# A graph network's edge stage: order of additions, width of attribute products, steps of buffer release, place of 24 scattered tiles

**Trace summary.** How to read it: one execution, slowest core, us unless ns; L and a number is a source line. 1 busy time by engine, 2 the same in 40 slices (tenths; PEclk the granted TensorE clock), 3 DMA queues, 4 the chain that set the end, 5 groups by cost and what they waited for, 6 DMA issues and landing times. The chain is left out here.

```text
span 6457.0 us, 176322 instructions
## 1 busy us (share of the span) xinstructions
PE 4621.8 (72%) x66492; PEld 4227.4 (65%) x66492; DVE 3696.0 (57%) x6427; ACT 2580.7 (40%) x5151; POOL 2895.0 (45%) x2761
## 2 busy tenths in 40 slices
PE   4888888875777777736666676667666667666667
PEld 3777777865767676726666666666666666666667
DVE  7788888875555555544534544444453443544455
ACT  3445555543444444423433433333343333433343
POOL 2566666655554545453334433433443443333340
PEclk8999999987998989966777777777777777777777
DMA  4533333333444433323333333333343333333331
GB/s 87 129 85 78 76 75 76 74 71 102 114 115 104 100 81 85 73 74 95 101 85 97 103 96 91 101 108 84 98 107 84 98 98 88 103 95 104 84 94 51
DMA packets 509091, 591.36 MB, mean 92 GB/s; under 512 B 203666, under 2 KB 462721, under 8 KB 508278
## 3 DMA queue, kind: packets, MB, share of 16 engines
q1 hardware_dynamic: 423190, 479.51, 28.5%
q0 software_dynamic: 84032, 103.47, 6.8%
q10 hardware_dynamic: 1266, 0.31, 0.0%
HBM read 481.80 MB, written 101.17 MB: 90 GB/s over the span
## 5 line engine op out<-in xcount | busy, mean ns | idle before, releaser
L1581 POOL DMA_INDIRECT sorted_edges<-edge_rows,edge_index x1356 | 1319.4, 973 | 2144.7 <-ACT edge_rows L1695 1689.6
L1100 POOL DMA_INDIRECT conv_got<-parts_table,conv_index x1060 | 1240.2, 1170 | 877.8 <-PE conv_sums L1146 399.3
L1215 ACT CAST conv_rows<-conv_rows_ps 128x384 bf16<-128x384 f32 x2226 | 998.3, 458 | 1285.8 <-PE conv_rows_ps L1129 1040.7
L1129 PE MATMUL conv_rows_ps<-parts,conv_hot_t 128*128 128x192 bf16 x8268 | 1117.9, 258 | 435.6 <-ACT conv_rows L1215 227.1
L1662 PE MATMUL edge_sums<-edge_parts,edge_hot 128*128 128x64 bf16 (+1 forms) x15582 | 825.4, 219 | 816.1 <-issue 565.7
L1662 PEld LDWEIGHTS edge_sums<-edge_parts,edge_hot 128*128 128x128 bf16 x15582 | 723.3, 115 | 909.0 <-issue 686.8
L1146 PE MATMUL conv_sums<-conv_rows,conv_hot_d 128*128 128x193 bf16 (+1 forms) x8268 | 1109.1, 256 | 0.4 <-issue 0.4
L1129 PEld LDWEIGHTS conv_rows_ps<-parts,conv_hot_t 128*128 128x128 bf16 x8268 | 704.2, 102 | 567.9 <-ACT conv_rows L1215 283.7
L1836 DVE TENSOR_TENSOR edge_a_ps<-edge_a_ps,edge_edges 128x448 f32<-128x448 f32 x322 | 203.5, 632 | 1398.1 <-remote 974.4
L1641 PE MATMUL edge_a_ps<-parts,edge_hot_t 128*128 128x64 bf16 x15582 | 794.0, 218 | 116.5 <-issue 110.9
L1641 PEld LDWEIGHTS edge_a_ps<-parts,edge_hot_t 128*128 128x128 bf16 x15582 | 738.0, 116 | 151.6 <-issue 144.9
(11 more groups left out here) (206 smaller groups left out, 5579.7 us busy)
## 6 DMA issues: line engine op xcount, KB each, us to landing
edge_slot_row<-slot_rows SPq DMA_DIRECT2D x371, 224.0 KB
conv_slot_row<-slot_rows SPq DMA_DIRECT2D x424, 192.0 KB
edge_edges<-sorted_edges SPq DMA_DIRECT2D x322, 224.0 KB
conv_slot_row<-slot_rows SPq DMA_DIRECT2D x318, 160.0 KB
edge_dst_row<-dst_rows SPq DMA_DIRECT2D x226, 192.0 KB
edge_attr<-in_edge_attr SPq DMA_DIRECT2D x225, 192.0 KB
sorted_edges<-edge_rows,edge_index POOLq DMA_INDIRECT x1356
sorted_edges<-conv_zero SPq DMA_DIRECT2D x28, 632.0 KB
```

The lines of the kernel that those rows point to most:

```text
L1100: pool.indirect_dma_start(got[g][:, f, 0:PARTS * D], None, k.parts_table, bass.IndirectOffsetOnAxis(ap=index[h][:, g, at:at + 1], axis=0)) ...
L1129: mm = pe.matmul(rows_ps[(bs * h + i) % banks][:, at:at + PARTS * D], hot_t[home[g]][:, v, u * P:(u + 1) * P], k.parts[:, 2 * (GU * g + u) ...
L1215: act.copy(rows[i % bufs][:, 0:n, 0:PARTS * D], rows_ps[(bs * h + i) % banks][:, 0:n * PARTS * D].rearrange("p (u d) -> p u d", u=n)).then ...
L1581: pool.indirect_dma_start(k.sorted, bass.IndirectOffsetOnAxis(ap=index[s.part.ring][0:used, at:at + 1], axis=0), rows[j][0:used, t, :], No ...
```

**Timings so far.**

| | before |
|---|---|
| median of 3 runs | 6391.44 us |
| the profiled execution's own time | 6458.73 us |
| its span in the profile | 6457.0 us |
| TensorE busy, 4800 to 5200 us | 273.06 us of 400, granted clock 0.75 |
| VectorE busy, same stretch | 182.26 us |
| ScalarE busy, same stretch | 146.90 us |
| GpSimd busy, same stretch | 152.03 us |

**Task.**

```python
h = jnp.maximum(_layernorm(x, axis=-1), 0.0)
x = x + L0(h, edge_index)          # two sage convolutions: mean over edges of h[src], two matmuls each
h = jnp.maximum(_layernorm(x, axis=-1), 0.0)
x = x + L1(h, edge_attr_64, src, dst)

def L1(n_embed, e_embed, senders, receivers):
    inp = jnp.concatenate([n_embed[senders], n_embed[receivers], e_embed], axis=-1)
    h = jax.nn.relu(inp @ W1 + b1)
    msg = h @ W2 + b2
    return segment_mean(msg, senders)   # sums over the edges of a sender, divided by their count
```

**Patch.** Five things are done. VectorE adds the sums of the group two back before it adds the edges of the group now. The attribute product of a part takes two tiles in one matmul of 128 columns against the block-diagonal weights. Early groups do their attribute products first (four, of which three take two units), then the receivers' products, then the senders', and two new semaphores tell ScalarE and VectorE after each step that `early_t` and `early_hot` are free. The last four chunks (24 tiles) of early attributes are no longer scattered before the edge stage; they are loaded into the edge stage's own row buffers and scattered in its second slot. In the second convolution's projection 5 chunks are scattered in place of 9; the number from there on until the edge stage stays.

```diff
-EARLY_BUFS, BETWEEN, AFTER = 4, 9, 3
+EARLY_BUFS, BETWEEN, AFTER = 4, 5, 3
+EARLY_LAST = EARLY * ES - (ES - 1)
...
+    def load_to(self, eng, c, rows):
+        at = (ES * FIRST_EARLY + c) * P
+        eng.dma_start(rows[:], self.attr[at:at + P]).then_inc(self.k.early_landed[c % EARLY_BUFS], 16)
+    def wait_chunk(self, eng, c):
+        eng.wait_ge(self.k.early_scattered[c % EARLY_BUFS], 16 * ET * (c // EARLY_BUFS + 1))
+    def send(self, pool, c, t, rows, index):
+        if t == 0:
+            pool.wait_ge(self.k.early_landed[c % EARLY_BUFS], 16 * (c // EARLY_BUFS + 1))
+        pool.indirect_dma_start(self.k.early_sorted, bass.IndirectOffsetOnAxis(ap=index, axis=0),
+                                rows[:, t, :], None).then_inc(self.k.early_scattered[c % EARLY_BUFS], 16)
...
-                    k.early.load(sp, first + (g - 1) * GROUPS // (GROUPS - 1) * 3 // 4)
+                    k.early.load(sp, min(first + (g - 1) * 3 // 4, early + EARLY_BUFS))
...
+                if s.number == 1 - NG:                       # sync: loads the four chunks
+                    for j in range(1, ES):
+                        k.early.load_to(sp, EARLY * ES - ES + j, rows[j])
...
+                if s.number == 1 - NG:                       # gpsimd: scatters them
+                    pool.wait_ge(late_made, 1)
+                    for j in range(1, ES):
+                        for t in range(ET):
+                            k.early.send(pool, EARLY * ES - ES + j, t, rows[j], late_index[:, (j - 1) * ET + t:(j - 1) * ET + t + 1])
...
-                for t in range(ET):
-                    pe.matmul(rows_ps[:, t, :], attr_t[to][:, t // 2, :], k.edge_attr_w[:, t % 2, :], start=(t == 0), stop=False, skip_group_check=True)
+                for i in range(ET // 2):
+                    pe.matmul(rows_ps[:, 2 * i:2 * i + 2, :], attr_t[to][:, i, :], k.edge_attr_w[:], start=(i == 0), stop=False, skip_group_check=True)
...
                 if group.early:
+                    pe.wait_ge(early_ready, group.done)
+                    for i in range(QUAD):
+                        units, half = (slice(2 * i, 2 * i + 2), slice(0, 2)) if i < QUAD - 1 else (slice(GU - 1, GU), slice(1, 2))
+                        mm = pe.matmul(a_ps[at][:, units, :], early_t[:, i, :], k.edge_attr_w[:, half, :], start=(i == 0), stop=False, skip_group_check=True)
+                    mm.then_inc(early_used, 1)
...
+                    for u in range(GU):
+                        for v in range(2):
+                            for i in range(PARTS):
+                                mm = pe.matmul(a_ps[at][:, u, :], early_hot[:, v, u * P:(u + 1) * P], early_b[:, v, i * D:(i + 1) * D], start=False, stop=False, skip_group_check=True)
+                    mm.then_inc(early_hot_used, 1)
...
+                if isinstance(b, int) and b == 1 and j:       # scalar: before the row buffer is written
+                    k.early.wait_chunk(act, EARLY * ES - ES + j)
...
-                    act.wait_ge(expanded, group.number + NG)
+                wait_positive(act, early_used, group.done - 1)
...
-                    dve.wait_ge(expanded, group.number + NG)
+                wait_positive(dve, early_hot_used, group.done - 1)
...
+                if s.two_back is not None:
+                    add_sums(s.two_back)
                 if s.now is not None and not s.now.early:
                     add_edges(s.now)
-                if s.two_back is not None:
-                    add_sums(s.two_back)
```

More of the change, by code:

```diff
@@ L491, in load @@
     def load(self, eng, upto):
[L493 to L499, removed]
-            self.loaded += 1
-    def scatter(self, pool, tiles):
[L504 to L512, removed]
@@ L514, in wait_all @@
-    def wait_all(self, pool):
+        while self.loaded < min(upto, EARLY_LAST):
+            if self.loaded >= EARLY_BUFS:
+                self.wait_chunk(eng, self.loaded - EARLY_BUFS)
+            self.load_to(eng, self.loaded, self.rows[self.loaded % EARLY_BUFS])
+            self.loaded += 1
+    def load_to(self, eng, c, rows):
[3 more added lines that the diff above has]
+        eng.wait_ge(self.k.early_scattered[c % EARLY_BUFS], 16 * ET * (c // EARLY_BUFS + 1))
@@ new lines, in send @@
+    def send(self, pool, c, t, rows, index):
[3 more added lines that the diff above has]
+                                rows[:, t, :], None).then_inc(self.k.early_scattered[c % EARLY_BUFS], 16)
+    def scatter(self, pool, tiles):
+        for at in range(self.tiles, min(self.tiles + tiles, EARLY_LAST * ET)):
+            self.send(pool, at // ET, at % ET, self.rows[at // ET % EARLY_BUFS], self.index[:, at:at + 1])
+            self.tiles = at + 1
@@ L516, in wait_all @@
+    def wait_all(self, pool, chunks):
         for r in range(EARLY_BUFS):
-            pool.wait_ge(self.k.early_scattered[r], 16 * ET * len(range(r, EARLY * ES, EARLY_BUFS)))
+            self.wait_chunk(pool, max(c for c in range(chunks) if c % EARLY_BUFS == r))
 class EarlyTables:
@@ L707, in _ @@
                 k.early.scatter(pool, early * ET - k.early.tiles)
-                if early == EARLY * ES:
-                    k.early.wait_all(pool)
+                if early == EARLY_LAST:
+                    k.early.wait_all(pool, EARLY_LAST)
         if stored is None:
@@ L1413, in sum_edges @@
         distance, minus_node, one = o.tmp("distance", [P, GU * P], BF16), o.tmp("minus_node", [P, 1]), o.tmp("one", [P, 1])
+        late_index, late_made = o.tmp("late_index", [P, BT - ET], U32), o.sem("late_made")
         left = edges[NG - 2:NG]
@@ L1426, in sum_edges @@
         scalars_made, distant, other_made = o.sems("scalars_made", "distant", "other_made")
-        early_turned, early_ready, early_hot_made, early_b_landed = o.sems("early_turned", "early_ready", "early_hot_made", "early_b_landed")
+        early_turned, early_ready, early_used, early_hot_made, early_hot_used, early_b_landed = o.sems(
+            "early_turned", "early_ready", "early_used", "early_hot_made", "early_hot_used", "early_b_landed")
         block = own.enter_context(nc.Block())
@@ L1529, in take @@
                 if g == 0 and group.early and not isinstance(item, int):
+                    for j in range(1, ES):
+                        k.early.wait_chunk(sp, EARLY * ES - ES + j)
                     sp.wait_ge(expanded, NG * (item - 3) + 2 * NG)
@@ L1567, in slot @@
             def slot(s):
+                if s.number == 1 - NG:
+                    pool.wait_ge(late_made, 1)
+                    for j in range(1, ES):
+                        for t in range(ET):
+                            k.early.send(pool, EARLY * ES - ES + j, t, rows[j], late_index[:, (j - 1) * ET + t:(j - 1) * ET + t + 1])
                 if s.part is None:
@@ L1583, in _ @@
             in_turn(pool, slot)
+            k.early.wait_all(pool, EARLY * ES)
             for s in range(ES):
@@ L1636, in expand @@
                     pe.wait_ge(early_hot_made, group.done)
-                    pe.wait_ge(early_ready, group.done)
+                    for u in range(GU):
[3 more added lines that the diff above has]
+                    mm.then_inc(early_hot_used, 1)
                 for u in range(GU):
@@ L1640, in expand @@
                         for i in range(PARTS):
+                            first = v == 0 and i == 0 and not group.early
                             mm = pe.matmul(a_ps[at][:, u, :], hot_t[at][:, v, u * P:(u + 1) * P], k.parts[:, 2 * (GU * g + u) + v, i, :],
[L1642 to L1648, removed]
+                                           start=first, stop=(v == 1 and i == PARTS - 1), skip_group_check=group.early)
                 mm.then_inc(expanded, 1)
@@ L1731, in early_back @@
                 act.wait_ge(early_turned, group.done)
-                if group.g:
-                    act.wait_ge(expanded, group.number + NG)
+                wait_positive(act, early_used, group.done - 1)
                 act.copy(early_t[:], attr_ps[:]).then_inc(early_ready, 1)
@@ L1784, in _ @@
             dve.memset(one[:], 1.0).then_inc(scalars_made, 1)
+            dve.tensor_scalar(late_index[:], k.place[:, FIRST_EARLY + EARLY - 1, ET:BT], float((EARLY - 1) * RING_ROWS), None, ALU.add).then_inc(late_made, 1)
             for p in parts:
@@ L1824, in make_early_hot @@
                 dve.wait_ge(early_dst_landed[r], 16 * (len(range(r, NG, EARLY_ROWS)) * group.index + g // EARLY_ROWS + 1))
-                if g:
-                    dve.wait_ge(expanded, group.number + NG)
+                wait_positive(dve, early_hot_used, group.done - 1)
                 for v in range(2):
@@ L2129, in program @@
                 project(nc, k, "edge_in", D, [(slice((1 - i) * D, (2 - i) * D), io["L1_gnn_W1"][i * D:(i + 1) * D, :]) for i in range(2)], feed_norm, False, k.b_table, keep_own(k.edge_b1),
-                        early=EARLY * ES)
+                        early=EARLY_LAST)
         sum_edges(nc, k, io["edge_attr_64"])
```

**Estimate beforehand.** TensorE was taken to bound the edge stage. Savings of about 220 us (product), 49 (early groups) and 85 (additions) made 354 us, of which about six tenths, 215 us, were kept: 6176 us forecast, range 6030 to 6320.

**After the run.** Run time went down by 2.4%.

The changed kernel takes 6259.65 us (median of 10 runs, 6243.51 to 6271.9) against 6414.61 us for the kernel before in the runs beside it (10 runs, 6384.61 to 6444.96). The ratio is 0.9758, 95% interval 0.9736 to 0.9781: 155 us or 2.4% faster, where 6176 us had been forecast. The profiled execution took 6261.71 us, its span is 6259.9 us. The gain forecast was 215 us. The profiled execution of before took 6458.73 us, 44 us more than the median, so the two traces lie 197 us apart; of that difference some 42 us belong to the execution and not to the change.

A forecast was written before the change was run, and what follows sets the result against it.

The forecast's parts named there:

- The product's price: Attribute product in the edge stage: a 128-column matmul costs no more than 121 ns; 1356 fewer matmuls save about 220 us.
- six tenths: Share kept of the 354 us sum, for scatters holding TensorE up and the clock falling with more idling: 215 us.
- The order of the additions: VectorE's additions into acc, edge stage: sums added before waiting for the expansion remove half of TensorE's 169 us wait, about 85.
- the unexplained gaps: TensorE's 505 us waiting before the sums between 3500 and 6300 us, falling into GpSimd's scatters; taken to stay.
- The early groups: Early expansions lose 6 matmuls in each of 49 groups: 294 x 165 ns = 49 us saved.
- The 24 late tiles: Their 31 us of GpSimd scatters move from second projection to the edge stage's beginning; gain and loss of some 10 us cancel.
- strongest way to the other side: Gaps during scatters set the edge stage's pace, shorter products only lengthen them, 31 us of scatters paid: 6422 us; slower: 0.08.

**Why the prediction was right, and where its terms were off.**

The main cause of the 155 us is the attribute product of two tiles in one matmul. With that part alone undone the kernel took 6379 us, which makes it worth 116 us (plus or minus 21); its 2712 matmuls of 64 columns became 1356 of 128, and its busy time fell from 450 to 251 us between these two kernels. The direction was right, and the measured 6260 us lie within the range of 6030 to 6320 us, above the 6176 us forecast: 215 us of gain had been forecast.

- **The product's price.** The prediction took the price of a 128-column float32 matmul from a 256-column one, 105 ns for the columns, and held that it costs no more than the 121 ns of a 64-column one, for 220 us. Six now take 0.83 us at full clock and 1.63 us at the lower clock, 138 and 272 ns each, where twelve took 1.45 and 2.79 us; the busy time fell by 199 us, or by 161 us if it is set against the trace of the kernel before (412 us). The price was nearly right, a little too low.
- **What of it reaches the end.** The prediction kept six tenths of its whole sum, since some of the work saved lies where the scatters hold TensorE up. Of the product's 199 us, 116 arrived, 58%. That the share came so close is luck, for the reason was another. In slots without scatters VectorE's own eight instructions take 4.67 us, with the old product as with the new one, so the shorter product gains nothing there; the saving arrives in the other slots, those that the scatters disturb above all. Part of it is lost there too: TensorE's gaps in front of sums and expansions are 803 us with the old product and 969 us with the new one. With half of the scatters left out, the share that arrives is smaller, 47 of 148 us, not larger: 164 of 370 slots keep VectorE's pace (at most 4.75 us), and with the old product it was 165, where with all scatters the new product raised that count from 98 to 141. That a faster VectorE would let more of the saving through was not tried.
- **The order of the additions.** The prediction took half of TensorE's 169 us of waiting for acc as gain, 85 us before its factor of six tenths, 51 behind it. The wait did go, from 247 to 30 us over the stage; with the old order put back the kernel lost 38 us (plus or minus 33), which leaves the 51 open. The step that failed in the reasoning is another: the prediction let the unexplained gaps stand because the number of scatters does not change. The gaps in front of sums and expansions grew from 677 to 969 us. What ends most of VectorE's waits in this stage is TensorE: with the new order VectorE is idle for 706 us in front of the additions into acc, and in the kernel's code these wait only for TensorE's sums and for VectorE's own addition before. So TensorE, slowed during the scatters, makes VectorE late, and a late VectorE made TensorE wait for acc; with that loop cut, the time shows as gaps of TensorE itself. That the two are the same time is argued from these numbers; no run separates them.
- **The early groups.** Forecast 49 us from fewer matmuls alone, 29 behind the factor; with the old order and the old release of buffers put back the kernel lost 49 us (plus or minus 27), and TensorE's busy time grew by 43 us. The shorter waits for the buffers are in that too, and the two were not told apart.
- **The 24 late tiles.** The prediction held that gain and loss cancel. The traces show 27 us saved in the second projection and 36 us lost at the edge stage's beginning; with the tiles put back before the stage the kernel was 19 us faster (plus or minus 26). If it is anything, this part is a loss.

The four parts, each undone alone, sum to 116 + 38 + 49 - 19 = 184 us against 155 measured together: they overlap, or the intervals cover it.

What the edge stage loses most to is the scattering. With half of its scatters left out the kernel takes 5218 us, 1042 us less, 1.54 us for each scatter, where GpSimd spends 1.27 us on one: TensorE's gaps fall from 969 to 345 us and its granted clock in the steady stretch rises from 0.75 to 0.90. How a scatter holds TensorE up stays open. The prediction's strongest way to the other side was that these gaps set the pace, so that shorter products only lengthen them. It holds by half: the gaps did set much of the pace, and the shorter products did lengthen them, but not by all that was saved.

**What to carry to other kernels.**

Idle time that the profile puts down to no instruction should be set beside what the other engines are doing in those microseconds before it is called fixed: here it followed another engine's scatters, and it grew as soon as a named wait was taken away. A named wait of 200 us that lies in such a stretch may be worth a fifth of its length. Work taken from a busy engine counts where that engine paces the slot: compare the length of undisturbed slots with and without the work (here 4.67 us both times, which another engine's own work filled), and undo each part alone to see the share that arrives, 58% here and a third once more slots ran at the other engine's pace.

**What the runs showed of the hardware.**

While GpSimd issued its indirect scatters, TensorE's matmuls came slowly: a handful in 0.72 us, where 42 take 1.39 us otherwise, and 839 of some 970 us of its gaps lie within 0.4 us of a scatter. The profile puts 608 us of VectorE's waits in front of the additions into acc down to "remote", a signal whose sender it does not find; in the trace that signal is TensorE's own semaphore for finished sums, so these waits too are waits for TensorE. VectorE's own instructions were not slower: adding the edges took 629 ns on average with all scatters and with half of them.

Whether the gaps are late instructions, no run here shows. The page after lists this queue that brings instructions (packets, MB, the time its packets took as a share of 16 engines' span):

```profile
q8 instruction: 370, 6.06, 0.4%
```

That is 16.4 kB a packet. The Trainium skill, page "Runtime: NRT & Kernel Launch", section "Instruction fetch mechanics", says that each sequencer fetches its instructions over a DMA queue of its own in blocks of 16 KiB, and that crossing from one block to the next is mostly hidden. The size of the packets agrees. In the trace packets of this queue are under way during only 42 us of the gaps, 4%, and during 11% of the edge stage, so blocks under way do not fill the gaps.

The clock follows the gaps: the granted clock is 0.75 with all scatters and 0.90 with half of them, and one trace shows both levels, 1.63 us for six product matmuls right behind the gaps of a part (1.2 GHz) against 0.83 us in a slot without scatters (2.4 GHz). The Trainium skill, page "TensorE: Matmul & The Clock Gate", section "HAM oscillation — how this bites in real kernels", describes a kernel in which each tile's wait for DMA lowers the clock again, so that the next tile starts at the lower one; here too the lower level stands right behind idle time, though the idle time is of another kind.

One 128-column float32 matmul cost little more than a 64-column one, 138 against 121 ns at full clock (0.83 us for six, 1.45 us for twelve; each float32 product in the code stands in the trace as two such matmuls).
